# Small writes on ScalarE's queue, and another division of the first mixing's statistics

## The edit

The small writes of inverse deviations are issued by ScalarE instead of SyncE, in both normalisations, each with a semaphore of its own. In the first mixing the variances of two pairs share one bank; VectorE inverts them in one chain of integer shift and xor, a scale and three Newton steps instead of ScalarE's Ln and Exp; GpSimd multiplies by the broadcast instead of VectorE. The log and exp table is no longer loaded there. The main pass starts when 14 of 16 tiles (or pairs) are scaled and waits for the last two before its loop; the steps left over by the loop's four now stand ahead of it.

```diff
-    R.inputs, R.read, R.folded = X.scaled, (X.log, X.PAIRS), None
+    R.inputs, R.read, R.folded = X.scaled, (X.taken, X.GROUPS), None
...
+        @block.gpsimd
+        def _(pool):
+            X.gpsimd(pool)
...
+    def send(self, act, g):
+
+        act.wait_ge(self.rstd, g + 1)
+        act.dma_start(self.m.spread_in[g].rearrange("a c (r n) -> (c r) a n", n=32),
+                      self.inverse[:, 64 * g:64 * g + 64].rearrange("r (a n) -> r a n", a=2)).then_inc(self.sent[g], 16)
+
     def scalar(self, act):
         act.preload_act_table_set("natural_log_exp_and_others")
         for i in range(TILES):
@@ -1121,16 +1131,15 @@
             act.activation(self.square[:, i % 3, :], self.u[:, self.at(i)], self.m.ACT.Square).then_inc(self.squared, 1)
             if i % 2 == 1 and i > 1:
                 self.invert(act, i // 2 - 1)
+                self.send(act, i // 2 - 1)
         self.invert(act, self.GROUPS - 1)
+        self.send(act, self.GROUPS - 1)
 
     def sync(self, sp):
         for g in range(self.GROUPS):
             rows = self.m.spread_in[g]
             start = NT * COL_ORDER[2 * g]
-            sp.wait_ge(self.rstd, g + 1)
-            sp.dma_start(rows.rearrange("a c (r n) -> (c r) a n", n=32),
-                         self.inverse[:, 64 * g:64 * g + 64].rearrange("r (a n) -> r a n", a=2)).then_inc(self.sent, 16)
-            sp.wait_ge(self.sent, 16 * (g + 1))
+            sp.wait_ge(self.sent[g], 16)
             at_least(sp, self.scaled, 2 * (g - 3))
             for p in range(HALF):
...
-    LAG = 3
+    GROUPS = PAIRS // 2
+    HALF_EXPONENT, CENTRE = 0x3fffffff, 2.0 ** 62 / 0.7376
...
                 at_least(pe, self.squared, s + 1)
-                at_least(pe, self.log, s - 1)
+                at_least(pe, self.taken, s // 2 - 1)
                 for j in range(8):
                     for c in range(self.CPT):
                         at = CHUNKS * c + 32 * j
-                        last = pe.matmul(self.b_v[s % 2][32 * c:32 * c + 32, 0:32],
+                        last = pe.matmul(self.b_v[s // 2 % 2][32 * c:32 * c + 32, 32 * (s % 2):32 * (s % 2) + 32],
                                          m.const[:, C_PICK128 + 31 - j:C_PICK128 + 63 - j],
                                          self.square[s % 2][:, at:at + 32], start=(j == 0), stop=(j == 7))
                 last.then_inc(self.variance, 1)
...
+    def invert(self, dve, g):
+
+        ALU, I32 = self.m.ALU, mybir.dt.int32
+        v, h, t, y = self.v, self.minus_half_v, self.t, self.inverse[:, 64 * g:64 * g + 64]
+        done = 11 * g
+        dve.wait_ge(self.variance, 2 * g + 2)
+        dve.tensor_scalar(v, self.b_v[g % 2][:, 0:64], EPS, None, ALU.add).then_inc(self.taken, 1)
+        dve.wait_ge(self.taken, g + 1)
+        dve.tensor_scalar(h, v, -0.5, None, ALU.mult).then_inc(self.newton, 1)
+        dve.tensor_scalar(t.bitcast(I32), v.bitcast(I32), 1, self.HALF_EXPONENT,
+                          ALU.logical_shift_right, ALU.bitwise_xor).then_inc(self.newton, 1)
+        dve.wait_ge(self.newton, done + 2)
+        dve.tensor_scalar(y, t, self.CENTRE, None, ALU.mult).then_inc(self.newton, 1)
+        for n in range(3):
+            at = done + 3 + 3 * n
+            dve.wait_ge(self.newton, at)
+            dve.tensor_tensor(t, y, y, ALU.mult).then_inc(self.newton, 1)
+            dve.wait_ge(self.newton, at + 1)
+            dve.tensor_tensor(t, t, h, ALU.mult).then_inc(self.newton, 1)
+            dve.wait_ge(self.newton, at + 2)
+            dve.scalar_tensor_tensor(y, t, 1.5, y, ALU.add, ALU.mult).then_inc(self.rstd if n == 2 else self.newton, 1)
+        dve.wait_ge(self.rstd, g + 1)
+
+    def send(self, act, g):
+
+        act.wait_ge(self.rstd, g + 1)
+        act.dma_start(self.m.spread_in[g].rearrange("a c (r n) -> (c r) a n", n=32),
+                      self.inverse[:, 64 * g:64 * g + 64].rearrange("r (a n) -> r a n", a=2)).then_inc(self.sent[g], 16)
+
     def scalar(self, act):
         ACT = self.m.ACT
-        act.preload_act_table_set("natural_log_exp_and_others")
-        for s in range(-1, self.PAIRS):
-            if within(s + 1, self.PAIRS):
-                act.wait_ge(self.evicted, HALF * (s + 2))
-                at_least(act, self.variance, s)
-                act.activation(self.square[(s + 1) % 2], self.pair(s + 1), ACT.Square).then_inc(self.squared, 1)
-            if within(s, self.PAIRS):
-                inverse = self.inverse[:, 32 * s:32 * s + 32]
-                act.wait_ge(self.variance, s + 1)
-                act.activation(inverse, self.b_v[s % 2][:, 0:32], ACT.Ln, bias=self.m.eps[:, :]).then_inc(self.log, 1)
-                act.wait_ge(self.log, s + 1)
-                act.activation(inverse, inverse, ACT.Exp, scale=-0.5).then_inc(self.rstd, 1)
+        for i in range(self.PAIRS):
+            if i % 2 == 1 and i > 1:
+                self.send(act, i // 2 - 1)
+            act.wait_ge(self.evicted, HALF * (i + 1))
+            at_least(act, self.variance, i - 1)
+            act.activation(self.square[i % 2], self.pair(i), ACT.Square).then_inc(self.squared, 1)
+        self.send(act, self.GROUPS - 1)
 
     def sync(self, sp):
         for s in range(self.PAIRS):
-            rows = self.m.spread_mix[s]
-            sp.wait_ge(self.rstd, s + 1)
-            sp.dma_start(rows.rearrange("c (r n) -> (c r) n", n=32), self.inverse[:, 32 * s:32 * s + 32]).then_inc(self.sent, 16)
-            sp.wait_ge(self.sent, 16 * (s + 1))
+            rows = self.m.spread_in[s // 2, s % 2]
+            sp.wait_ge(self.sent[s // 2], 16)
             at_least(sp, self.scaled, s - 3)
             sp.dma_start(self.wide[s % 4].rearrange("q (c x) -> q c x", x=CHUNKS),
                          rows[:, 0:CHUNKS].partition_broadcast(128)).then_inc(self.spread[s % 4], 16)
 
     def vector(self, dve):
         by_col = lambda v: v.rearrange("p (c r) -> p c r", r=BROWS)
-        for s in range(self.PAIRS + self.LAG):
-            if within(s, self.PAIRS):
-                for p in range(HALF):
-                    dve.wait_ge(self.mixed, HALF * s + p + 1)
-                    dve.tensor_scalar(self.m.wide2[:, self.cols(s), BROWS * p:BROWS * p + BROWS],
-                                      by_col(self.b_y[HALF * (s % 2) + p][:, :]), self.bias, None, self.m.ALU.add)\
-                        .then_inc(self.evicted, 1)
-            k = s - self.LAG
-            if within(k, self.PAIRS):
-                dve.wait_ge(self.spread[k % 4], 16 * (k // 4 + 1))
-                dve.wait_ge(self.squared, k + 1)
-                dve.tensor_tensor(self.pair(k), self.pair(k), self.wide[k % 4], self.m.ALU.mult).then_inc(self.scaled, 1)
+        for s in range(self.PAIRS):
+            for p in range(HALF):
+                dve.wait_ge(self.mixed, HALF * s + p + 1)
+                dve.tensor_scalar(self.m.wide2[:, self.cols(s), BROWS * p:BROWS * p + BROWS],
+                                  by_col(self.b_y[HALF * (s % 2) + p][:, :]), self.bias, None, self.m.ALU.add)\
+                    .then_inc(self.evicted, 1)
+            if s % 2 == 0 and s > 1:
+                self.invert(dve, s // 2 - 1)
+        self.invert(dve, self.GROUPS - 1)
+
+    def gpsimd(self, pool):
+        for s in range(self.PAIRS):
+            pool.wait_ge(self.spread[s % 4], 16 * (s // 4 + 1))
+            pool.wait_ge(self.squared, s + 1)
+            pool.tensor_tensor(self.pair(s), self.pair(s), self.wide[s % 4], self.m.ALU.mult).then_inc(self.scaled, 1)
 
 
...
-    def over_steps(self, pe, count, step):
-
+    def over_steps(self, pe, count, step, late=None):
+
+        head = count % 4
+        for k in range(1, head + 1):
+            step(k, k % 2)
+        if late is not None:
+            pe.wait_ge(*late)
         with pe.Fori(0, count // 4) as u:
-            for k in range(1, 5):
+            for k in range(head + 1, head + 5):
                 step(u * 4 + k, k % 2)
-        for k in range(count - count % 4 + 1, count + 1):
-            step(k, k % 2)
-
-    def main_pass(self, pe, done, ready, base):
+
+    def main_pass(self, pe, done, ready, base, late=None):
...
-        self.over_steps(pe, COLS - 2, step)
+        self.over_steps(pe, COLS - 2, step, late)
...
-        pe.wait_ge(self.inputs, COLS // 4)
+        pe.wait_ge(self.inputs, COLS // 4 - 2)
         for g in range(self.GROUPS):
             self.step_a(pe, g, WARM - 1, warm[0][:, self.cols[g]], summed, stepped, WARM - 1)
             self.step_b(pe, g, 0, 0)
-        self.main_pass(pe, summed, stepped, WARM)
+        self.main_pass(pe, summed, stepped, WARM, (self.inputs, COLS // 4))
```

More of the change, by code:

```diff
@@ L130, in program @@
         m.spread_in = nc.dram_tensor("spread_in", (TILES // 2, 2, 4, 8 * CHUNKS // 2), F32, kind="Internal").ap()
-        m.spread_mix = nc.dram_tensor("spread_mix", (COLS // 4, 4, 4 * CHUNKS), F32, kind="Internal").ap()
         m.const = sb("const", [128, C_END])
@@ L1074, in __init__ @@
```

(7 more changed lines are left out.)

## The computation

```python
h = tok(x)                                     # window attention with rotary positions
h = h + attn(layernorm(h))                     # two layers of a recurrence, below
h = h + ffn(layernorm(h))                      # routed experts

def attn(x):                                   # 16384 tokens in sequences of 512, 128 wide
    x = x @ in_W.T + in_b
    for l in range(2):
        bx = x @ B_W[l].T + B_b[l]
        dx = x @ D_W[l].T + D_b[l]
        hs = scan(lambda h, b: tanh(h @ A_W[l].T + b), 0, bx)
        y = hs @ C_W[l].T + C_b[l] + dx
        x = layernorm(x + y) * ln_w[l] + ln_b[l]
    return x @ out_W.T + out_b
```

## Where the time went without the edit

| what | us |
|---|---|
| time before, median of 3 runs (lowest, highest) | 813.24 (812.51, 815.69) |
| the profiled execution: its own time, its span in the trace | 810.34, 808.6 |
| first normalisation with the warm pass of layer 1 | 247 to 311 |
| GpSimd's multiplies there: two of 128x512 | 2.5 |
| a pair of broadcasts there, from issue to landing | 6.6 |
| VectorE's eviction of one 128x512 half in the first mixing | 0.7 to 0.8 |
| VectorE's multiply of one 128x1024 pair there | 1.23 |
| Ln and Exp of one block there; the table load for tanh | 0.27 and 0.23; 1.28 |
| first mixing with the warm pass of layer 2 | 390 to 491 |

### Profiler output for the unedited kernel

One profiled execution on the slowest core, in us unless ns is written; L12 is line 12 of the kernel. 1 busy time (PEld: TensorE's weight loads), 2 busy tenths in 40 slices (PEclk: granted clock), 3 DMA queues, 4 the chain that ended last, 5 costly groups with the idle time before them and its releaser, 6 DMA issues. The chain is left out here.

```text
span 808.6 us, 23434 instructions
## 1 busy us (share of the span) xinstructions
PE 728.3 (90%) x8977; PEld 483.0 (60%) x8977; DVE 413.0 (51%) x600; ACT 472.7 (58%) x907; POOL 265.2 (33%) x284
## 2 busy tenths in 40 slices
PE   4699999999979996999797699999799899799997
PEld 3466666666645695888343288888455423366664
DVE  3699999999986520000354420000388835255555
ACT  2377777777754473666322266666488847544442
POOL 3988889898900341000000000000000047422220
PEclk9899999999999997999999989999999989799999
DMA  3023223321001330000034440000000000001111
GB/s 87 15 79 91 64 66 104 105 76 53 28 2 31 86 86 23 0 0 0 14 106 106 107 103 1 0 0 0 1 0 1 0 0 1 1 26 40 48 44 53
DMA packets 55150, 33.33 MB, mean 41 GB/s; under 512 B 25162, under 2 KB 51384, under 8 KB 55096
## 3 DMA queue, kind: packets, MB, share of 16 engines
q1 hardware_dynamic: 54358, 31.99, 14.2%
q10 hardware_dynamic: 738, 0.58, 0.3%
HBM read 20.49 MB, written 4.72 MB: 31 GB/s over the span
## 5 line engine op out<-in xcount | busy, mean ns | idle before, releaser
L1309 PE MATMUL bank<-big,wt 128*128 (+1 forms) x704 | 139.1, 280 | 0.0
L1343 ACT ACTIVATE big<-bank,dvec 128x128 f32 x256 | 94.1, 368 | 53.6 <-PE bank L1303 44.5
L966 POOL CAST halves<-big 128x512 fp32r<-128x512 f32 x16 | 9.8, 612 | 351.8 <-ACT big L955 351.5
L1303 PE MATMUL bank<-big,wt 128*128 (+1 forms) x504 | 111.0, 302 | 0.7
L1309 PEld LDWEIGHTS bank<-big,wt 128*128 128x128 f32 x704 | 109.4, 196 | 0.1
L1286 DVE TENSOR_TENSOR ring<-big,entry 128x128 f32<-128x128 f32 x4 | 1.2, 293 | 181.8 <-ACT big L1343 181.5
L770 ACT ACTIVATE big<-bank 128x1024 f32<-128x1024 f32 x64 | 65.6, 1025 | 41.0 <-PE bank L601 41.0
L1303 PEld LDWEIGHTS bank<-big,wt 128*128 128x128 f32 x504 | 77.1, 190 | 20.6 <-issue 14.9
L700 DVE TENSOR_REDUCE big<-bank 128x16 f32<-128x1024 f32 x64 | 78.0, 1219 | 9.0 <-PE bank L588 8.7
L588 PE MATMUL bank<-big 32*64 32x256 f32 x1024 | 71.0, 392 | 12.2 <-POOL big L817 8.1
L703 DVE TENSOR_TENSOR big<-bank,big 128x1024 f32<-128x1024 f32 x64 | 78.4, 1225 | 3.9
(11 more groups left out here) (164 smaller groups left out, 1308.8 us busy)
## 6 DMA issues: line engine op xcount, KB each, us to landing
big<-spread_mix SPq DMA_DIRECT2D x16, 512.0 KB, 5.0
big<-big SPq DMA_DIRECT2D x56, 128.0 KB, 2.0
big<-in_x SPq DMA_DIRECT2D x32, 128.0 KB, 2.4
big<-spread_in SPq DMA_DIRECT2D x16, 256.0 KB, 5.3
out<-big SPq DMA_DIRECT2D x32, 128.0 KB, 1.7
experts<-in_L_ffn_Wr SPq DMA_DIRECT2D x4, 512.0 KB, 4.3
const<-in_consts ACTq DMA_DIRECT2D x1, 450.0 KB, 4.3
spread_in<-wt SPq DMA_DIRECT2D x8, 32.0 KB, 5.1
```

The lines of the kernel that those rows point to most:

```text
L1303: pe.matmul(self.bank[g][k % 2], self.w_a, state, start=False, stop=True).then_inc(done[g], 1)
L1309: pe.matmul(self.bank[g][par], self.w_b[g], x, start=True, stop=False)
L1343: act.activation(self.state_at(k, g), self.bank[g][par], self.m.ACT.Tanh, bias=self.bias).then_inc(ready[g], 1)
```

## On the chip

The kernel now needs 0.98% less time.

The changed kernel took 806.01 us (median of 5 runs, 803.72 to 807.25) against 813.24 us: a ratio of 0.9902, with a 95% interval of 0.9875 to 0.9928. It is faster, but by 7.2 us and not by the 20.7 forecast, and it lies 6 us outside the range. The profiled execution spans 802.1 us (808.6 before).

A forecast was written before the change was run, and what follows sets the result against it. TensorE with ScalarE was taken to bound both recurrences, each starting late because of statistics traffic. 813.2 less 9 (layer 1) and 11.7 (mixing) gave 792.5 us, range 786 to 800.

The forecast's parts named there:

- The new mixing of layer 2: Layer 2's mixing: VectorE no longer waits for broadcasts before evicting, first tanh at about 458.2 instead of 469.9 us; gain 11.7 us.
- Layer 1: End of layer 1's warm pass: ScalarE's 8.3 us stall and about 1.5 of half-clock steps go, 0.7 is lost; gain 9 us.
- The half-clock steps: Layer 1, behind ScalarE's stall: some steps at half clock vanish with the stall, worth about 1.5 us.
- The estimate that the scaled inputs are ready near 292 us: Layer 1: last deviation at 279.8, 6.6 us to landing, 2.5 of GpSimd multiply; inputs ready before the warm pass's 302.7.
- VectorE's load in the mixing: Mixing, per two pairs: 3.1 us of inversion and 3.2 of evictions make 6.3 of 7.33 us, so TensorE's 3.67 us period holds.
- The last stretch: Mixing's end: last statistics about 453 us, then inversion (3.1 instead of 0.6) and write issue (0.6); first tanh about 458.2.
- the way to a slower kernel: Mixing: inversion chains of 8 us or more, evictions slowed by GpSimd, pairs about 6 us, layer-1 gain lost: 818 us; slower: 0.02.

## Afterwards

### Why the prediction was wrong

**Main cause.** The kernel became faster by 7.2 us, and all of it comes from layer 1's normalisation, whose small writes to memory no longer stand between the broadcasts on SyncE's queue: moved alone to ScalarE, they gave 804.4 us against 813.0. The new mixing of layer 2, from which 11.7 us were forecast, gave nothing. Its inversion is a chain of small VectorE operations on SBUF, and each that starts while a GpSimd multiply of 2.36 us runs is held until that ends. With the multiplies kept away from the chains, each chain took 3.1 us and TensorE kept 3.67 us a pair (one step of the mixing, 128x1024 values), but for one stop of 2.4 us; beside them the chains took 4.3 to 7.3 us and a pair 4.75. With the inversion on ScalarE and the multiplies left on GpSimd the kernel took 793.6 us.

**Layer 1: right.** Forecast was that ScalarE's 8.25 us stall before the last steps of the warm pass goes, that 1.5 us of steps at half clock go with it and that 0.7 us are lost to the write ahead of the table load: 9 us. Measured at layer 1's end: 8.3 us in the profiled execution. It varies: in a profiled execution with this part alone it was 4.5 us, where the normalisation began 1.1 us later and one write held ScalarE for 2.15 us. Here the writes on ScalarE cost 0.37 us each, and the first tanh came 1.06 us later, 0.3 of which lies ahead of this stage. The half-clock steps did vanish: behind the stall a single group's step had come every 0.85 us from 310.98 on; now the pair of groups takes about 1.05 us at once, and the granted clock from 304 to 378 is 1.00 (0.96 from 310 to 386 before). The estimate that the scaled inputs are ready near 292 us (its named terms, 279.8 + 6.6 + 2.5, make 288.9; the other 3 are not named) was 7 us too early (299.25): broadcasts landed after 7.0 us instead of 5.3 and the small writes after 4.3, up to 8.3. It cost nothing, since the warm pass needs them only at 304, but 5 us of slack are left and not 12.

**VectorE's load in the mixing: the step that failed.** The prediction put the twelve small operations of an inversion at 0.25 us each, 3.1 us, added 3.2 us of evictions, found 6.3 us of VectorE's work in the 7.33 us of two pairs and concluded that TensorE's period of 3.67 us holds. The sizes were right for operations that nothing holds (0.18 to 0.23 us, 3.1 us a chain), and so was the conclusion while GpSimd was idle or nearly so: up to 412.75 us the period is 3.67 us. What was missing is a term for the multiplies that the same change starts on GpSimd. They run 4.7 us of every two pairs' 7.3 (two of 2.36), so a chain of 3.1 us can hardly avoid them. The eight chains lasted 40.9 us in all instead of 25.0, so 15.9 us were spent held, 2.0 of them in the last chain. Part of the others went into slack in the loop; the stretch from first to last statistics came out at 64.7 us, where 55 had been forecast and 56.8 were measured with GpSimd held back.

**The last stretch: same cause.** From the start of the last statistics to the first tanh the forecast allowed 5.2 us (453.0 to 458.2). Its own terms make 6.1: the 3.0 us of before, 2.5 more for the chain and 0.6 for the write. Measured were 7.7 us, against 3.2 with ScalarE inverting. The last chain ran into a multiply (one operation of 2.25 us) and took 5.2 us; without that hold the stretch would have taken 5.6 us (estimate, 7.7 less the 2.0 held). So even an unheld chain, which stands right ahead of the first tanh, is longer there by some 2.4 us than Ln and Exp.

**The start of the mixing.** A smaller miss: from its first product to the first statistics it took 8.8 us (381.96 to 390.75) instead of 7.6 (390.26 to 397.86). The first four products of 128x512 took 3.78 us instead of 3.17, while 1.98 us are usual, and the four ahead of them 2.08 instead of 1.60. The granted clock was 0.74 from 378 to 391. It is hardly chance: the two other kernels that invert on VectorE need 8.7 and 8.6 us here, the one with the inversion on ScalarE 7.6 and the one with the old mixing 7.5. Why the clock rises later in them isn't known.

**What the prediction named as the way to a slower kernel** was chains of 8 us and evictions slowed by GpSimd, 818 us in all. The chains did grow, to 7.3 us at most, though not by themselves. The evictions did not: 0.74 to 0.75 us in all runs, with GpSimd or without.

The Trainium skill has this, under "SBUF — State Buffer", "Who interferes with whom": VectorE and GpSimd share one pair of ports, held for the whole instruction by whichever starts first, and a VectorE instruction with at most one SBUF input outside the two-port modes does not contend. The traces agree: held operations ended 0.05 to 0.08 us behind the multiply, the longest held operation shrank from 2.4 to 0.8 us when each multiply was cut into four, and evictions from PSUM stayed at 0.75 us. Held too, up to 2.37 us, were tensor_scalar operations with a single SBUF input; no run here shows which mode they ran in.

### What to carry to other kernels

When a change moves work to GpSimd and at the same time puts small SBUF operations on VectorE, cost each small operation at its own time plus what is left of the GpSimd instruction that it meets, and look at which of the two will run at the same moment. Evictions from PSUM ran beside GpSimd at their old 0.75 us; a chain of dependent SBUF operations is better placed on ScalarE if that has room: the inversion on ScalarE was worth another 12.4 us here (806.0 to 793.6 us). And a small write that others wait for should not share an issuing queue with the large transfers that it starts: moved alone to another engine's queue, such writes gave the whole measured gain.

### What the runs showed of the hardware

- A VectorE operation of 0.2 us with its inputs in SBUF took up to 2.42 us beside a GpSimd tensor_tensor of 2.36 us. This held for tensor_scalar with one SBUF input, for tensor_tensor and for scalar_tensor_tensor. The int32 shift with xor was held too, for 0.77 us at most, with the multiply in quarters. The 128x64 tensor_scalar that reads PSUM took 0.23 us at most in the three kernels that have it, beside GpSimd or not.
- When GpSimd's instructions are short and follow each other, the two engines alternate: VectorE got in one operation for each quarter of a multiply. A quarter took 0.73 us, with VectorE at work in SBUF or idle, where a fourth of the whole multiply is 0.59 us.
- A write on another engine's queue is not fast while broadcasts run: 4.6 us to landing in the mixing (32 KB, median of 8, longest 7.5), against 4.7 us on the broadcasts' own queue before (16 KB), and 1.6 us when nothing else ran. What the change gained was that the next broadcast no longer waits to be issued until a write behind the last one has landed: in the first normalisation the last broadcast was issued by 288.9 us instead of 302.2, though each took longer to land (7.0 instead of 5.3 us). In the mixing they overlap too (7.2 instead of 5.0 us to landing), and more is moved at a time (120 GB/s from 413 to 456 us, 107 before from 406 to 467).
- TensorE stood still for 1.3 to 2.4 us in the middle of a step's matrix products, four times in three kernels, with no wait that the profile shows. Why is open.
